# Reordered hand-overs in a fused four-layer kernel, with the first residual add of half of the rows made by TensorE

## The edit

The square of the scan's Taylor branch moves from ScalarE to VectorE, as does the copy of the last projection row of B; the two halves of the scan are finished one after the other. In the first norm TensorE adds the input of sequences 0 and 1 with a product by the identity into the same PSUM bank; VectorE adds sequences 2 and 3 only, takes the statistics of 0 and 1 from PSUM, and ScalarE normalises these from PSUM into `X`; three PSUM pairs are used instead of two. GpSimd's router constants are made ahead of the roots. The ranks take one product less and one subtraction less; in every fourth group of the one-hot tables the token number is put on the low half with its relu and not on the high half. In the second norm ScalarE and VectorE share the tiles in another way. In the long convolution direct products stand between the carry products, and the last addition is split. The last tile of the last feed-forward is rounded in two parts, by GpSimd and by VectorE. Of the diff, its core:

```diff
...
+FIRST = 4
+HSPLIT = 3 * P
+LN2_ACT = (3, 4, 3, 4, 3, 4, 3, 2)
...
-            for g in range(NT // 4):
-                roots(g, "ln1_var", "ln1_root", lambda v: step_rows(v, g))
...
+            for g in range(NT // 4):
+                roots(g, "ln1_var", "ln1_root", lambda v: step_rows(v, g))
...
-                round_h(i, k)
+                if ahead > 0:
+                    round_h(i, k)
+                else:
+                    pool.wait_ge(s("hq_summed"), i + 1)
+                    cols = lambda v, f=1: v[:, 0:HSPLIT // f]
+                    rounded(cols(hq[k]), cols(hq_w[k]), cols(hq_m[k]), cols(hq_scale[k], FB), HSPLIT).then_inc(s("hq_ready"), 1)
...
             for h, own in enumerate(halves):
                 act.wait_ge(s("soft_plus"), h + 1)
-                nc.scalar.activation(s_y[:, own], s_v[:, own], ACT.Square, bias=half3, scale=a_neg).then_inc(s("dA_square"), 1)
                 nc.scalar.activation(scanA[:, own], s_v[:, own], ACT.Exp, scale=a_neg).then_inc(s("Abar_ready"), 1)
-            rows_in(B - 1, 1, rowB)
...
-                ln_apply(j, "ln1_root", "x1_ready", range(j, NT, TB))
+                act.wait_ge(s("ln1_root"), j + 1)
+                for b in range(B):
+                    i = b * TB + j
+                    last = nc.scalar.activation(X[:, i, :], psum[j % 3][:, 0, D * b:D * (b + 1)] if b < 2 else X[:, i, :], ACT.Identity,
+                                                bias=minus[:, i:i + 1], scale=rstd[:, i:i + 1])
+                last.then_inc(s("x1_ready"), 1)
...
-                nc.scalar.activation(own, own, ACT.Relu, bias=1.0, scale=-1.0).then_inc(s("act_lo"), 1)
+                for i in range(2):
+                    tok = slice(2 * g + i, 2 * g + i + 1)
+                    last = nc.scalar.activation(own[:, i, :, :], own[:, i, :, :], ACT.Relu, bias=r_tok[:, tok], scale=r_ntok[:, tok])
+                last.then_inc(s("act_lo"), 1)
 
             for g in range(UNITS // HG):
+                if g % LO_ACT == LO_ACT - 1:
+                    continue
                 act.wait_ge(s("hi_ready"), g + 1)
                 for i in range(2):
...
-                ln_apply(g, "ln2_root", "x2_ready", range(4 * g, 4 * g + 3))
+                ln_apply(g, "ln2_root", "x2_ready", range(4 * g, 4 * g + LN2_ACT[g]))
...
             def out_rows(j):
-                if j >= 2:
-                    pe.wait_ge(s("y1_read"), j - 1)
+                if j >= 3:
+                    pe.wait_ge(s("y1_read"), j - 2)
+                    pe.wait_ge(s("x1_ready"), j - 2)
                 for h in range(2):
-                    last = nc.tensor.matmul(psum[j % 2][:, h, :], scanC[:, P * j:P * (j + 1)], woB[:, 512 * h:512 * h + 512],
-                                            start=True, stop=True)
-                last.then_inc(s("y1_done"), 1)
+                    last = nc.tensor.matmul(psum[j % 3][:, h, :], scanC[:, P * j:P * (j + 1)], woB[:, 512 * h:512 * h + 512],
+                                            start=True, stop=(h == 1))
+                nc.tensor.matmul(psum[j % 3][:, 0, :].rearrange("p (b d) -> p b d", d=D), ident[:, :], X4[:, 0:2, j, :],
+                                 start=False, stop=True).then_inc(s("y1_done"), 1)
...
+            pe.wait_ge(s("x1_ready"), TB)
             pe.wait_ge(s("picked"), 1)
-            nc.tensor.matmul(bank(0)[:, 0:NT * E], r_ones, r_up, start=True, stop=False)
-            nc.tensor.matmul(bank(0)[:, 0:NT * E], before, r_M, start=False, stop=True)
-            last_tile = slice((NT - 1) * E, NT * E)
-            nc.tensor.matmul(bank(1)[:, 0:E], r_ones, r_up[:, last_tile], start=True, stop=False)
-            nc.tensor.matmul(bank(1)[:, 0:E], r_ones, r_M[:, last_tile], start=False, stop=True).then_inc(s("ranks_done"), 1)
+            sums = r_exc.rearrange("p (e t) -> p t e", e=E)
+            nc.tensor.matmul(bank(1)[:, 0:E], r_ones, sums[:, NT - 1, :], start=True, stop=True)
+            nc.tensor.matmul(bank(0)[:, 0:NT * E], before, r_M, start=True, stop=False)
+            nc.tensor.matmul(bank(0)[:, 0:NT * E].rearrange("p (t e) -> p t e", e=E), r_ones, sums, start=False, stop=True).then_inc(s("ranks_done"), 1)
...
             enter(0)
             for b in range(BATCHES):
+                if b == 0:
+                    direct(0, 0, 1)
                 carry(b, 0)
-                if b:
-                    leave(b - 1)
+                if b == 0:
+                    direct(0, 1, 2)
+                else:
+                    leave(b - 1, 0, QUAD if b < BATCHES - 1 else QUAD // 2)
                 carry(b, 1)
                 if b + 1 < BATCHES:
                     enter(b + 1)
+                else:
+                    leave(b - 1, QUAD // 2, QUAD)
                 carry(b, 2)
-                direct(b)
-            leave(BATCHES - 1)
+                direct(b, 2 if b == 0 else 0, QUAD)
+            leave(BATCHES - 1, 0, QUAD)
...
+            dve.wait_ge(s("proj_done"), B)
+            rows_late(B - 1, 1, rowB)
+            rows_late(B - 1, 2, rowC)
             for h, own in enumerate(halves):
                 dve.wait_ge(s("soft_log"), h + 1)
                 V.scalar_tensor_tensor(out=s_v[:, own], in0=rowD[:, own], scalar=0.0, in1=s_u[:, own], op0=ALU.max, op1=ALU.add
                                        ).then_inc(s("soft_plus"), 1)
+            dve.wait_ge(s("soft_plus"), 2)
             for h, own in enumerate(halves):
-                dve.wait_ge(s("dA_square"), h + 1)
+                link(V.tensor_scalar(s_y[:, own], s_v[:, own], a_neg, 1.5, ALU.mult, ALU.add))
+                link(V.tensor_tensor(s_y[:, own], s_y[:, own], s_y[:, own], ALU.mult))
                 V.tensor_scalar(s_y[:, own], s_y[:, own], 1.0 / 6.0, 0.625, ALU.mult, ALU.add)
                 dve.wait_ge(s("Abar_ready"), h + 1)
                 link(V.tensor_scalar(s_q[:, own], scanA[:, own], -1.0, a_inv, ALU.add, ALU.mult))
+                link(V.copy_predicated(s_q[:, own], a_mask.broadcast_to([P, L // 2]), s_y[:, own]))
                 if h == 0:
-                    dve.wait_ge(s("rows_in"), 3 * (XC - 1) + 2 * (B - XC + 1))
-                link(V.copy_predicated(s_q[:, own], a_mask.broadcast_to([P, L // 2]), s_y[:, own]))
+                    dve.wait_ge(s("rowC_in"), B - XC + 2)
                 link(V.tensor_tensor(rowB[:, own], s_q[:, own], rowB[:, own], ALU.mult))
-                before_ = at_bias if h == 0 else scanC[:, L // 2 - 1:L // 2]
-                link(V.tensor_tensor_scan(scanC[:, own], scanA[:, own], rowB[:, own], before_, ALU.mult, ALU.add))
-                if h == 1:
-                    for own_ in halves:
-                        V.tensor_tensor(scanC[:, own_], scanC[:, own_], rowC[:, own_], ALU.mult).then_inc(s("scanC_ready"), 1)
+                link(V.tensor_tensor_scan(scanC[:, own], scanA[:, own], rowB[:, own], at_bias if h == 0 else h_half, ALU.mult, ALU.add))
+                if h == 0:
+                    link(V.tensor_copy(h_half, scanC[:, L // 2 - 1:L // 2]))
+                V.tensor_tensor(scanC[:, own], scanC[:, own], rowC[:, own], ALU.mult).then_inc(s("scanC_ready"), 1)
...
             def ln1_in(j):
                 dve.wait_ge(s("y1_done"), j + 1)
-                ins = V.tensor_tensor(X4[:, :, j, :], X4[:, :, j, :],
-                                      psum[j % 2][:, :, :].rearrange("p a (c d) -> p (a c) d", d=D), ALU.add)
-                ins.then_inc(s("y1_read"), 1)
+                V.tensor_tensor(X4[:, 2:4, j, :], X4[:, 2:4, j, :], psum[j % 3][:, 1, :].rearrange("p (b d) -> p b d", d=D), ALU.add
+                                ).then_inc(s("y1_read"), 1)
+                summed = [psum[j % 3][:, 0, D * b:D * (b + 1)] for b in range(2)]
+                for n in range(2):
+                    V.bn_stats(stats[:, n, :], summed[n])
                 dve.wait_ge(s("y1_read"), j + 1)
-                ln_var(range(j, NT, TB), lambda v: step_rows(v, j), "ln1_var")
+                for n in range(2, 4):
+                    last = V.bn_stats(stats[:, n, :], X4[:, n, j, :])
+                link(last)
+                for n in range(4):
+                    last = V.bn_aggr(mv[:, n * TB + j, :], stats[:, n, :])
+                link(last)
+                V.tensor_scalar(step_rows(ve, j), step_rows(mv[:, :, 1], j), LN_EPS, None, ALU.add).then_inc(s("ln1_var"), 1)
...
-            link(V.tensor_tensor_scan(r_exc, r_reset.rearrange("p e t -> p (e t)"), r_p2, 0.0, ALU.mult, ALU.add))
-            V.tensor_tensor(te(r_up), et(r_exc).rearrange("p e t -> p t e"), te(r_M), ALU.subtract).then_inc(s("picked"), 1)
+            V.tensor_tensor_scan(r_exc, r_reset.rearrange("p e t -> p (e t)"), r_p2, 0.0, ALU.mult, ALU.add).then_inc(s("picked"), 1)
...
+            def add_conv(n, lo, hi, parts=((0, 0), (0, 1), (1, 0), (1, 1))):
+                for a, par in parts:
+                    own = xs[:, n, par, a][:, lo:hi]
```

(121 more changed lines are left out.)

21 lines of the change are left out of this document (12 added, 9 removed).

## The program it belongs to

```python
x = _layernorm(x + _L0_attn_ref(x, ...))   # 4-tap convolution, projection to 80, selective scan over 1024 steps, projection to 256
x = _layernorm(x + _L0_ffn_ref(x, ...))    # router over 8 experts, top 2, 256 -> 1024 -> 256, relu
x = _layernorm(x + _L1_attn_ref(x, ...))   # long convolution with 64 kernels made of companion matrices
x = _layernorm(x + _L1_ffn_ref(x, ...))    # FP4-rounded gate, up and down products, 256 -> 704 -> 256, silu
```

```python
A_bar = jnp.exp(dA)                                    # dA = softplus(delta) * A
taylor = 1.0 + dA / 2.0 + dA * dA / 6.0
B_bar_scale = jnp.where(jnp.abs(A) < eps, taylor, (A_bar - 1.0) / A_safe)
B_bar = B_bar_scale * B_in
_, h = jax.lax.associative_scan(combine, (A_bar, B_bar), axis=1)
y = C * h @ Wout + b_out
```

## The kernel as it stood

| quantity | value |
|---|---|
| time, median of 3 | 1067.33 us (1062.72 to 1068.16) |
| time of the profiled execution | 1066.39 us |
| span of its profile | 1064.7 us |
| PE busy | 942.0 us (88%) |
| DVE busy | 627.9 us (59%) |
| ACT busy | 418.8 us (39%) |
| POOL busy | 469.2 us (44%) |
| mean granted clock of TensorE | 0.94 of full |

### Profiler output for the unedited kernel

The page is one execution under the profiler, slowest core; times in us unless marked ns, Lnnn a source line. Parts: engine busy times, 40 slices in busy tenths (PEclk is TensorE's granted clock), DMA queues, the critical chain, the costliest instruction groups (busy, mean ns, idle before and its releaser), DMA issues.

```text
span 1064.7 us, 21285 instructions
## 1 busy us (share of the span) xinstructions
PE 942.0 (88%) x5840; PEld 780.9 (73%) x5841; DVE 627.9 (59%) x1782; ACT 418.8 (39%) x1124; POOL 469.2 (44%) x619
## 2 busy tenths in 40 slices
PE   5873679999979999999999999359589999999995
PEld 4221669999979989999999999259456667667663
DVE  5868735555434545545024545421578889999983
ACT  6545623443424434444444434442223333333331
POOL 1013033443424434444344443320258888888863
PEclk8977789999989999999999999759789999999998
DMA  5039836676869999775977764620000000000000
GB/s 180 2 128 358 257 124 198 174 213 197 190 201 263 299 290 271 207 214 162 281 229 209 212 196 121 188 46 2 1 1 10 20 15 15 15 15 15 15 20 20
DMA packets 126018, 148.33 MB, mean 139 GB/s; under 512 B 52556, under 2 KB 104600, under 8 KB 125336
## 3 DMA queue, kind: packets, MB, share of 16 engines
q1 hardware_dynamic: 111288, 128.67, 38.2%
q0 software_dynamic: 13680, 19.05, 9.7%
q10 hardware_dynamic: 1008, 0.13, 0.1%
HBM read 120.18 MB, written 31.84 MB: 143 GB/s over the span
## 4 chain that ended last, share of the span: by engine, by line
PE 78%; DVE 9%; SPq 3%; DMA 3%; ACT 3%; issue 2%; POOL 1%; DVEq 0%; POOLq 0%; ACTq 0%
PE bank L1001 23%; PE bank L1011 21%; PE bank L1159 14%; PE bank L1185 8%; PE bank L1171 2%; DVE stats L1318 2%; PE bank L1099 2%; DMA W<-in_L_ffn_w 2%; PE bank L1110 1%; DVE W L1261 1%; PE bank L1030 1%; PE bank L1089 1%; DVE X L1327 1%; SPq L381 1%; PE bank L1118 1%
## 5 line engine op out<-in xcount | busy, mean ns | idle before, releaser
L1001 PEld LDWEIGHTS bank<-X,W 128*128 128x128 f32 x2272 | 268.6, 194 | 13.7 <-issue 9.3
L1001 PE MATMUL bank<-X,W 128*128 128x128 f32 x2272 | 269.6, 278 | 8.8 <-DMA W<-in_L_ffn_w 7.7
L1011 PE MATMUL bank<-W,X 128*128 x1136 | 257.0, 379 | 0.7 <-DVE X L1444 0.7
L1011 PEld LDWEIGHTS bank<-W,X 128*128 128x128 f32 x1136 | 210.3, 190 | 26.8 <-issue 1.1
L503 POOL DMA_INDIRECT x_rows<-X,scatter_ids x71 | 114.5, 1613 | 260.7 <-ACT X L742 113.5
L729 ACT ACTIVATE X<-bank,b1T 128x128 f32<-128x128 f32 x568 | 161.7, 368 | 103.4 <-PE bank L1001 102.8
L1444 DVE TENSOR_TENSOR X<-bank,X 128x256 f32<-128x256 f32 x71 | 30.2, 425 | 269.3 <-PE bank L1011 269.3
L1159 PE MATMUL bank<-W 128*128 128x352 f32 x512 | 161.6, 470 | 0.9 <-ACT W L790 0.9
L1433 DVE SCALAR_TENSOR_TENSOR W<-kac,W 128x64 f32<-128x64 f32 x511 | 146.1, 286 | 16.5
L1159 PEld LDWEIGHTS bank<-W 128*128 128x128 f32 x512 | 97.3, 195 | 51.2 <-issue 3.8
L742 ACT ACTIVATE X<-X 128x256 f32<-128x256 f32 x71 | 36.1, 509 | 204.6 <-DVE X L1444 204.6
(11 more groups left out here) (233 smaller groups left out, 1085.7 us busy)
## 6 DMA issues: line engine op xcount, KB each, us to landing
W<-in_L_ffn_w SPq DMA_DIRECT2D x79, 1024.0 KB, 5.6
x_rows<-X SPq DMA_DIRECT2D x16, 512.0 KB, 8.4
X<-in_L_attn_x SPq DMA_DIRECT2D x8, 512.0 KB, 8.9
t_rows<-k_rows SPq DMA_DIRECT2D x4, 1024.0 KB, 9.5
R<-t_rows SPq DMA_DIRECT2D x4, 1024.0 KB, 8.4
X<-x_rows SPq DMA_DIRECT2D x8, 512.0 KB, 7.4
out<-X SPq DMA_DIRECT2D x32, 128.0 KB, 1.7
v_rows<-W SPq DMA_DIRECT2D x3, 1024.0 KB, 11.2
```

Source lines behind the costliest of these rows:

```text
L1001: last = nc.tensor.matmul(bank(2 + 2 * k + hb)[:, P * q:P * q + P], w1_cur[k][:, kt, (4 * hb + q) * P:(4 * hb + q + 1) * P], xgT[k][:, kt, ...
L1011: last = nc.tensor.matmul(bank(6)[:, 0:D], hT[k][:, q, :], W2[:, bass.ds(e * (HT * D) + q * D, D)], start=(q == 0), stop=(q == HT - 1))
```

## Expected

TensorE was taken to set the pace in the expert tiles and last feed-forward, left alone; savings in the serial stretches around them sum to 18.0 us of 1067.3, giving 1049.3, taken as 1050 us, range 1043 to 1060.

## Measured

New time over old: 0.9863, so faster.

The changed kernel takes 1052.52 us, the median of 4 executions (1049.16 to 1055.41), against 1067.74 us (1062.72 to 1069.83) for the kernel before. The ratio is 0.9863 with a 95% interval of 0.9817 to 0.9909: 15.2 us, or 1.4%, less. The profiled execution took 1049.16 us; its span is 1047.4 us, against 1064.7 us before, so the two traces differ by 17.3 us; it was the fastest of the four.

A forecast was written before the change was run, and what follows sets the result against it.

The forecast's parts named there:

- the parts ahead of the expert stage: Scan, first norm, router and tables, up to the first expert tile: together 9.3 us less.
- the parts behind it: Second norm 1.5 us, convolution products in TensorE's gaps 1.6, last addition 2.0, last tile 3.6 us less.
- Start of the first norm: Scan: with VectorE's waits of 2.02 and 3.33 us removed, the first norm step starts near 67.3 instead of 71.79, 4.5 us earlier.
- First norm: Half of the 1.22 us add moves to TensorE, but about 3.15 us per step stays; nothing counted.
- the four terms named for the ring: First norm, three banks: VectorE about 2.6 us, GpSimd 1.7, ScalarE 2.1, TensorE 2.6, giving about 3.15 us per step.
- Router: Earlier GpSimd constants give 0.9 us of a 2.77 us wait; one add and one product less give 1.1 us.
- Tables: ScalarE limits them; eight fewer scalings of 0.32 us save about 2.5 us, one VectorE operation less 0.3.
- Second norm: Behind the expert stage: moving rows between ScalarE and VectorE gives 1.5 us.
- Third norm's start: Of the last 2.48 us addition only four tiles' part stands ahead of the third norm; 2.0 us saved.
- Long convolution: Convolution products placed in TensorE's gaps give 1.6 us.
- The end: GpSimd's 1.67 and 1.38 us rounding halved and shared; last products start near 1048.7 instead of 1052.30, 3.6 us.
- The rival: Earlier expert stage meets unfinished stores or longer weight stalls costing over 20 us: 1070 us; slower by over 0.5%: chance 0.02.

## Afterwards

### Why the prediction was right, and where its steps were not

The prediction was 1050 us with a range of 1043 to 1060, and 1052.52 us was measured. The sign and the size were right, but the sum was right by two errors that nearly cancel: the parts ahead of the expert stage were forecast to give 9.3 us and gave 2.6, the parts behind it were forecast to give 8.7 and gave 13.3. That the total came out near is luck to that extent.

The main cause of the outcome is the shortening of the serial stretches around the long convolution and at the end. The later parts of the change alone, in the kernel before, took 1054.15 us beside 1067.16: 13.0 us less (interval 6.8 to 18.1), where the whole change gave 15.2. By the traces of the kernel before and the changed one, the second norm is 1.7, the long convolution 4.3, the third norm's start 2.0 and the end 4.0 us, and 1.3 more stand between the first and the last gate products, a stretch that the kernel before took in 273.1 and in 271.9 us in its two profiles. The direct products in the first batch's gaps, alone in the kernel before, gave 3.8 us (ratio 0.9961, 0.9945 to 0.9977).

- Start of the first norm, forecast 4.5 us earlier, measured 0.7. The step that failed was the sum over the scan by its waits alone. The waits of 2.02 and 3.33 us did go, but the same change put the second sequence's taps ahead of the small bias operations, which hold ScalarE's copy of the fourth sequence by 5.31 us and start the projections at 30.4 instead of 25.3 us. The sum had no term for this. With the taps alone put back behind these operations, the first norm began at 67.2 us, where 67.3 was forecast, and the kernel took 1049.56 us, in a range that overlaps the changed kernel's.
- First norm, forecast no gain from the identity product, as a bank is held until ScalarE has normalised from it and a ring of three banks gives about 3.15 us per step. The step did take 3.15 us, but the four terms named for the ring, 2.6, 1.7, 2.1 and 2.6 us, make 9.0 and so 3.0 us per step; the ring turned in 9.39 us. The bank is also the smaller part of it: TensorE's waits for ScalarE come to about 1 us over the norm, an estimate from the starts of its products, while TensorE is busy 21.6 of 23 us, with 0.86 us per step for the identity product. VectorE's saved half microsecond per step comes back as waits for TensorE, 3.8 us in all. No run shows which of the two would set the pace without the other. With the norm as before in the changed kernel the time was 1052.83 against 1052.52 us, and the norm 0.85 us longer, most of it behind the last step.
- Router, forecast 0.9 us for the constants and 1.1 for the operations less. The constants' wait is gone and was worth 1.0 us: 28.3 us from the first addition to the router in the kernel before, 27.3 with the constants early and the norm's additions as before. The operations gave 0.5 us: VectorE's chain to the ranks is 0.6 us shorter, but then it waits 1.94 us for the product of the ranks, where it waited 1.72.
- Tables, forecast 2.5 us, measured 0.6 us longer. The failed step counts eight scalings of 0.32 us less and leaves out what takes their place: in four groups the relu is now 1.09 us instead of 0.63, which is 1.8 us more. ScalarE's stretch fell only from 17.3 to 16.65 us, and the group for which TensorE waits last was ready 16.4 us after the start of the stage, both before and in the changed kernel with TensorE kept busy ahead of the stage by products that nobody reads. On top the clock stayed low longer; with those products the stage took 19.3 us again.
- Second norm, forecast 1.5, measured 1.7: two groups of four tiles now take 4.18 us together, and a single one took 2.25. Third norm's start, forecast 2.0, measured 2.0.
- Long convolution, forecast 1.6, measured 4.3. The step counted the filled gaps and not the clock. It was full some 6 us after the first product instead of 13, and three groups of the same products ran 2.9 us shorter. The first batch's two direct products in the gaps, with nothing else changed, made the convolution 49.2 us long instead of 52.9 and 52.1. That the filled gaps bring the early rise rests on this run's 3.8 us and on six profiles with them and three without, one of which rose early as well; what decides an execution without them is not settled. The Trainium skill, in "TensorE: Matmul & The Clock Gate", section "What's actually happening", says that the number of slow products at a start varies from run to run of one kernel. By that rule a single trace is no price for such a term, and the traces point the same way: 13 and 11 us in two profiles of one kernel, and 4 us in another kernel with the same empty gaps.
- The end, forecast 3.6 by an earlier start of the last products, measured 4.0. They started 9.4 instead of 11.6 us after the last gate products ended, which is 2.3 us, and ran 3.02 instead of 4.74 us, 1.7 us, at a granted clock of 1.00 where it had been 0.66 on average. The start was forecast 1.3 us too early, and the clock was not forecast; the two nearly cancel.
- The rival, an expert stage that waits longer for weights or stores, did not come. The stage waited for weights 6.4 us in the changed kernel and 7.7 before, but 10.2 in the second profile of the kernel before. So the difference lies within the scatter from execution to execution. The whole stage is 1.4 of the 17.3 us between the traces.

### What to carry to other kernels

Price every moved piece of a reordering, also one that looks like tidying: here one line moved on VectorE cost 4 us at the start of the first norm, while the part that named the change was worth less than 1 us. A wait taken off one engine pays only if the ring of engines and buffers behind it gets shorter, and work handed to another engine only if that engine has room: the identity product took TensorE from 17.1 busy of 26 us to 21.6 of 23. When work is moved into TensorE's short gaps after a long idle time, count the clock as well as the gap, and count it from more than one trace.

### What was not expected of the hardware

TensorE's clock rose at very different times for the same instructions: about 13 and 11 us after the first product of the convolution in two profiles of one kernel, and 4 us after it in a kernel with the same gaps. It fell after short idle times too: with the second sequence's taps put back, an idle time of 2.30 us ahead of the first norm was followed by a granted clock of 0.57 of full over 4 us, and of the 3.95 us gained there 1.70 were lost again before the router. In the changed kernel TensorE was idle 1.77 us at the same place, and the clock stayed full.
